# Feed-forward block in token halves, with FF2 computed by seven block products over pairs of token tiles

## What was changed

All 4,096 hidden columns are now computed by FF1 sets of seven products: 16 units (8 hidden ranges for each half of the tokens), 32 sets. FF2 also uses the seven-product scheme: for each pair of token tiles `j` and `j + 4` and each slab of 1,024 hidden columns, seven block products of four matmuls (`pair_prod`), 32 pairs in all. In step `s` the products of pair `s - 4` stand between those of FF1 set `s`; the last four pairs follow alone. The hidden activations of a half lie in `H`, in the part of `R` that held rows 8 to 15; those rows are stored in the output tensor `y` (`spill`) and read back (`fetch`) once the first half is finished. FF2 weights are loaded as whole slabs of 1,024 rows, and their three block sums, and those of the hidden blocks, are made on chip. `wd_tile` has nothing between its first eight tiles, reads its operand from `T`, and the `x` rows for its residual are loaded into `R`.

```diff
...
+    H = at("H", 16384, BF16, oR + 32 * KB)
+    HF = [at("HF%d" % k, 1536, BF16, oS3 + 10 * KB + 3 * KB * k) for k in range(2)]
+    F1 = [at("F1_%d" % k, 4096, BF16, o) for k, o in enumerate((oS2, oS2 + 8 * KB, oS4 + 4 * KB))]
+    W2 = [at("W2_%d" % k, 8192, BF16, o) for k, o in enumerate((oS0, oS1))]
+    W2T = [at("W2T%d" % k, 2048, BF16, o) for k, o in enumerate((oS4, oXA + 2 * KB, oS4 + 12 * KB))]
+    FT = at("FT", 6144, BF16, oG)
+    FX = at("FX", 3072, BF16, oG + 12 * KB)
...
+    arow = lambda i: R[:, i * 1024:(i + 1) * 1024]
+    frow = lambda i: R[:, (i % 8) * 1024:(i % 8 + 1) * 1024]
+    rrow = lambda i: R[:, ((i + 8) % 16) * 1024:((i + 8) % 16 + 1) * 1024]
...
-    FUNITS = range(12)
+    FUNITS = range(16)
...
+    PAIRS = range(32)
+    PRORD = "1563724"
+    PLAST = [(g + x, o) for g in (28, 30) for o in PRORD for x in range(2)]
+    POUT = {"1": (0, 0), "2": (0, 0), "5": (1, 1), "6": (0, 1), "3": (0, 1), "7": (1, 1),
+            "4": (1, 0)}
...
+    def pbanks(g):
+        if g >= 28:
+            return 2 * (g - 28), 2 * (g - 28) + 1
+        return g % 2, 1 - g % 2
+    def pbank(g, o):
+        return pbanks(g)[0 if o in "1674" else 1]
...
+        def pair_prod(g, o):
+            c, b = g // 4, pbank(g, o)
+            u0, u1 = ("f", 2 * c, 1, "21"), ("f", 2 * c + 1, 1, "21")
+            formed = lambda x: g_h.at((g, x)) if g >= 28 and x > 2 else v_h.at((g, x))
+            take(b)
+            if o == "1":
+                pe.wait_ge(*d_w2[w2s(c)].at(c))
+                pe.wait_ge(*a_ge.at(u0))
+                lhs, rhs = hblk(g, 0, 0), wquad(c, 0, 0)
+            elif o == "5":
+                pe.wait_ge(*v_w.at((c, 1)))
+                pe.wait_ge(*formed(1))
+                lhs, rhs = hsum(g, 1), wqsum(1)
+            elif o == "6":
+                pe.wait_ge(*v_w.at((c, 2)))
+                pe.wait_ge(*formed(2))
+                lhs, rhs = hsum(g, 2), wqsum(2)
+            elif o == "3":
+                pe.wait_ge(*formed(4))
+                lhs, rhs = hsum(g, 3), wquad(c, 1, 1)
+            elif o == "7":
+                pe.wait_ge(*formed(3))
+                pe.wait_ge(*g_wf.at((c, 3)))
+                lhs, rhs = hblk(g, 1, 0), wquad(c, 0, 1)
+            elif o == "2":
+                pe.wait_ge(*a_ge.at(u1))
+                lhs, rhs = hblk(g, 0, 1), wquad(c, 1, 0)
+            else:
+                pe.wait_ge(*g_wf.at((c, 4)))
+                lhs, rhs = hblk(g, 1, 1), wqsum(3)
+            start = o in "152"
+            for n in range(4):
+                mm = e.matmul(bank(b), lhs[:, n // 2, n % 2, :], rhs[:, n, :],
+                              start=start and n == 0, stop=n == 3, skip_group_check=not start)
+            mm.then_inc(*p_d((g, o)))
+            free[b] = v_f.at((g, o))
...
+        def ff_set(s):
+            k, q = s // 2, s % 2
+            p, u, X, g = k // 8, ("f", k, q), ubank(q), s - 4
...
+            def p1():
+                pe.wait_ge(*g_w.at(u))
+                take(X)
+                if q == 0 and p == 0:
+                    for c in range(4):
+                        pe.wait_ge(*a_h2.at((0, c)))
+                elif p == 1:
+                    pe.wait_ge(*a_h2.at(("B", 7)))
+                prod(X, A(0, 0), tok(p, 0, 0)).then_inc(*p_m(u + ("1",)))
...
+            for n, product in enumerate((p1, p5, p6, p2, p7, p3, p4)):
+                product()
+                if g >= 0:
+                    pair_prod(g, PRORD[n])
...
-        for hc in range(8):
-            ff1(0, hc)
-        for n in range(3):
-            for hc in range(8):
-                ff1(n + 1, hc)
-            for tile in range(4):
-                second(n, tile, 1, "f2_0")
-        for _, k, q in FSETS:
-            ff_set(k, q)
+        for s in range(32):
+            ff_set(s)
+        for g, o in PLAST:
+            pair_prod(g, o)
         for s in range(16):
             wd_tile(s)
-            if s < 8:
-                ff_last(s)
...
+        def late_ln(i):
             ve.wait_ge(*v_o.at(i))
-            ln_stats(32 + i, rrow(i))
-            neg_mean(32 + i)
+            ln_stats(32 + i, arow(i))
+            newton(32 + i)
...
+        def pair_read(g, o):
+            l, n = POUT[o]
+            j = g % 4
+            i = 8 * (g // 16) + j + 4 * l
+            r = frow(i)[:, n * 512:n * 512 + 512]
+            ve.wait_ge(*p_d.at((g, o)))
+            if o in "372":
+                ve.wait_ge(*v_f.at((g, {"3": "6", "7": "5", "2": "1"}[o])))
+            elif g % 16 < 4:
+                ve.wait_ge(*g_b2.at(i))
             else:
-                ve.wait_ge(*v_r.at(fdone(k - 1, t)))
-            e.tensor_tensor(rrow(i)[:, cols], rrow(i)[:, cols], bank(b, 2)[:, cols],
-                            ALU.add).then_inc(*v_r(f))
-        def ff_adds(f, n):
-            for x in fadds(f, n):
-                if f[0] == "b":
-                    half_second(*x)
+                ve.wait_ge(*v_f.at((g - 4, {"6": "3", "1": "2", "5": "7", "4": "4"}[o])))
...
+            e.tensor_tensor(r, r, bank(pbank(g, o)), ALU.add).then_inc(*v_f((g, o)))
...
+        def pair_form(g, x):
+            A = lambda l, u: hblk(g, l, u)
+            S1, S2, S4 = [hsum(g, n) for n in (1, 2, 3)]
+            k = 2 * (g // 4) + 1
+            if x == 1:
+                ve.wait_ge(*a_ge.at(("f", k, 1, "1")))
+                if g >= 2:
+                    ve.wait_ge(*p_d.at((g - 2, "3")))
+                e.tensor_tensor(S1, A(1, 0), A(1, 1), ALU.add).then_inc(*v_h((g, 1)))
+            elif x == 2:
+                ve.wait_ge(*v_h.at((g, 1)))
+                e.tensor_tensor(S2, S1, A(0, 0), ALU.subtract).then_inc(*v_h((g, 2)))
+            elif x == 3:
+                e.tensor_tensor(A(1, 0), A(0, 0), A(1, 0), ALU.subtract).then_inc(*v_h((g, 3)))
+            else:
+                ve.wait_ge(*a_ge.at(("f", k, 1, "21")))
+                ve.wait_ge(*v_h.at((g, 2)))
+                e.tensor_tensor(S4, A(0, 1), S2, ALU.subtract).then_inc(*v_h((g, 4)))
...
+        def down_form(c, x):
+            B = lambda u, n: wquad(c, u, n)
+            ve.wait_ge(*d_w2[w2s(c)].at(c))
+            if x == 1:
+                if c:
+                    ve.wait_ge(*p_d.at((4 * c - 1, "5")))
                 else:
-                    ff_add(x)
-        def ff_set(k, q):
+                    ve.wait_ge(*p_o.at(15))
+                e.tensor_tensor(wqsum(1), B(0, 1), B(0, 0), ALU.subtract).then_inc(*v_w((c, 1)))
...
+        def ff_set(s):
+            k, q, g = s // 2, s % 2, s - 4
             u, X = ("f", k, q), ubank(q)
-            CPq, CQq = fCP[q], fCQ[k // 6][q]
-            fill = ffillers(k, q)
-            ff_adds(fill[0], 0)
-            ff_adds(fill[1], 1)
+            j = g % 4
+            if g > 0:
+                pair_read(g - 1, "4")
+            if g >= 0:
+                if j == 0:
+                    for x in (1, 2, 3):
+                        pair_form(g, x)
+                pair_read(g, "1")
+                if j == 0:
+                    pair_form(g, 4)
+                if j < 3:
+                    pair_form(g + 1, 1)
+                pair_read(g, "5")
+                if j < 3:
+                    pair_form(g + 1, 2)
+                    pair_form(g + 1, 3)
+                else:
+                    down_form(g // 4 + 1, 1)
+                pair_read(g, "6")
+                if j < 3:
+                    pair_form(g + 1, 4)
+                else:
+                    down_form(g // 4 + 1, 2)
+                if s == 15:
+                    ff_token_sum(1, 1)
+                pair_read(g, "3")
+            elif s < 3:
+                late_ln(13 + s)
+            elif s == 3:
+                down_form(0, 1)
+            if s == 15:
+                ff_token_sum(1, 2)
             ve.wait_ge(*p_m.at(u + ("7",)))
             ve.wait_ge(*a_c.at(u + ("5",)))
-            e.tensor_tensor(CQq[:, :], bank(X), CQq[:, :], ALU.add).then_inc(*v_m(u + ("T",)))
+            e.tensor_tensor(fCQ[q][:, :], bank(X), fCQ[q][:, :], ALU.add).then_inc(*v_m(u + ("T",)))
+            if g >= 0:
+                pair_read(g, "7")
             ve.wait_ge(*p_m.at(u + ("3",)))
             ve.wait_ge(*a_c.at(u + ("2",)))
-            e.tensor_tensor(CPq[:, :], bank(X + 1, 2), CPq[:, :],
+            e.tensor_tensor(fCP[q][:, :], bank(X + 1, 2), fCP[q][:, :],
                             ALU.add).then_inc(*v_m(u + ("P",)))
-            ff_adds(fill[2], 2)
-            ff_adds(fill[3], 3)
+            if g >= 0:
+                pair_read(g, "2")
+            elif s == 3:
+                down_form(0, 2)
+            if s == 15:
+                ff_token_sum(1, 3)
+                ff_token_sum(1, 4)
...
+            if i >= 13:
+                ff_token_sum(0, i - 12)
+        ff_token_sum(0, 4)
+        for s in range(32):
+            ff_set(s)
+        pair_read(27, "4")
+        for g in (28, 29):
+            pair_form(g, 1)
+            pair_form(g, 2)
```

(245 more changed lines are left out.)

406 lines of the change are left out of this document (160 added, 246 removed).

## What the kernel has to compute

```python
def _L0_attn_ref(x, ...):
    h = layer_norm(x, ln1_g, ln1_b)
    q, k, v = heads(h @ wq), heads(h @ wk), heads(h @ wv)
    attn = linear_attn(q, k, v)                 # softmax over d for q, over tokens for k
    x = x + attn @ wo + bo
    h = layer_norm(x, ln2_g, ln2_b)
    x = x + jax.nn.gelu(h @ w_ff1 + b_ff1) @ w_ff2 + b_ff2
    return x @ w_d + b_d

x = _layernorm(x + _L0_attn_ref(x, ...))
x = _layernorm(x + _L0_ffn_ref(x, w_gate, w_up, w_down))   # silu(x wg) * (x wu) @ wd
```

## Baseline

| | before |
|---|---|
| median of 3 runs | 1335.59 us |
| profiled execution, device time | 1334.98 us |
| its span on the slowest core | 1333.1 us |
| TensorE busy | 1293.3 us (97%) |
| VectorE busy | 717.9 us (54%) |
| ScalarE busy | 498.3 us (37%) |
| GpSimd busy | 597.0 us (45%) |
| mean DMA traffic | 109 GB/s |
| granted TensorE clock, all cores | 0.995 to 0.998 |

### Profiler output for the unedited kernel

The page is one execution under the profiler, slowest core; times in us unless marked ns, Lnnn a source line. Parts: engine busy times, 40 slices in busy tenths (PEclk is TensorE's granted clock), DMA queues, the critical chain, the costliest instruction groups (busy, mean ns, idle before and its releaser), DMA issues.

```text
span 1333.1 us, 18805 instructions; the slowest of 8 cores (1327.1 to 1333.1 us)
## 1 busy us (share of the span) xinstructions
PE 1293.3 (97%) x6089; PEld 594.2 (45%) x6204; DVE 717.9 (54%) x1032; ACT 498.3 (37%) x920; POOL 597.0 (45%) x445
## 2 busy tenths in 40 slices
PE   5999999999999999999999999999999999999995
PEld 4444444445444444444444444444444444444442
DVE  5756775255832235554545467644355556654546
ACT  4733333122674123333333355431323232554234
POOL 0024431206566223444344337516567766675532
PEclk9999999999999999999999999999999999999998
DMA  8675453196974404644954769953123333243203
GB/s 197 186 150 111 91 96 68 31 193 219 143 119 67 76 0 55 104 64 71 160 86 64 108 167 216 210 149 100 26 71 95 95 95 96 95 145 109 66 29 126
DMA packets 145486, 145.00 MB, mean 109 GB/s; under 512 B 93296, under 2 KB 130416, under 8 KB 141680
## 3 DMA queue, kind: packets, MB, share of 16 engines
q1 hardware_dynamic: 125152, 97.34, 28.5%
q0 software_dynamic: 19952, 46.14, 20.8%
q10 hardware_dynamic: 288, 0.33, 0.1%
HBM read 152.70 MB, written 8.39 MB: 121 GB/s over the span
## 4 chain that ended last, share of the span: by engine, by line
PE 87%; DMA 5%; DVE 4%; ACT 2%; issue 2%; SPq 0%; DVEq 0%; ACTq 0%; POOLq 0%
PE PS L702 29%; PE PS L739 12%; PE PS L731 9%; PE PS L659 4%; PE PS L627 4%; PE PS L692 4%; PE PS L529 4%; PE PS L674 4%; PE PS L645 4%; PE PS L543 4%; PE PS L558 3%; PE PS L713 2%; PE PS L571 2%; DMA xsA<-xkv 2%; DMA xsB<-xkv 1%
## 5 line engine op out<-in xcount | busy, mean ns | idle before, releaser
L1163 DVE TENSOR_TENSOR R<-R,PS 128x1024 f32<-128x1024 f32 (+1 forms) x118 | 118.4, 1019 | 135.2 <-PE PS L739 134.9
L739 PE MATMUL PS<-F,GB 128*128 128x512 bf16 x755 | 180.1, 379 | 1.0 <-DVE R L1163 0.3
L1140 DVE SCALAR_TENSOR_TENSOR R<-PS,R 128x1024 f32<-128x1024 f32 x74 | 90.6, 1224 | 160.5 <-PE PS L731 160.0
L731 PE MATMUL PS<-WN,GB 128*128 128x512 bf16 x565 | 135.0, 379 | 0.6
L1855 POOL TENSOR_TENSOR FX<-F 128x512 bf16<-128x512 bf16 x24 | 27.7, 1153 | 210.8 <-DMA F<-wff 114.5
L1794 POOL TENSOR_TENSOR acc<-acc,Ering 128x1024 f32<-128x1024 f32 x31 | 66.1, 2133 | 110.7 <-ACT Ering L1484 108.3
L739 PEld LDWEIGHTS PS<-F,GB 128*128 128x128 bf16 x768 | 72.3, 98 | 94.1 <-issue 18.6
L529 PE MATMUL PS<-S,HT 128*128 128x512 bf16 x448 | 101.6, 379 | 1.3 <-ACT HT L1467 1.3
L1869 POOL TENSOR_TENSOR GB<-GB,CQ 128x512 bf16<-128x512 bf16 x20 | 23.3, 1164 | 146.3 <-DVE CQ L1213 146.3
L731 PEld LDWEIGHTS PS<-WN,GB 128*128 128x128 bf16 x576 | 54.6, 98 | 69.7 <-issue 10.1
L702 PE MATMUL PS<-T,F 128*128 128x512 bf16 x283 | 73.7, 379 | 0.3
(11 more groups left out here) (203 smaller groups left out, 2379.7 us busy)
## 6 DMA issues: line engine op xcount, KB each, us to landing
F<-wff POOLq DMA_DIRECT2D x24, 1024.0 KB, 16.2
WG<-wgT SPq DMA_DIRECT2D x10, 1024.0 KB, 10.2
WU<-wuT SPq DMA_DIRECT2D x10, 1024.0 KB, 12.4
WN<-wdT SPq DMA_DIRECT2D x10, 1024.0 KB, 7.5
xsA<-xkv SPq DMA_DIRECT2D x16, 512.0 KB, 5.9
xsB<-xkv SPq DMA_DIRECT2D x16, 512.0 KB, 4.5
R<-xkv SPq DMA_DIRECT2D x16, 512.0 KB, 9.7
xsD<-xkv SPq DMA_DIRECT2D x16, 512.0 KB, 4.3
```

The source lines that it names most:

```text
L731: mm = e.matmul(bank(hf), htile(k, hc, t), WN[k % 2][:, hc * 1024 + hf * 512:hc * 1024 + hf * 512 + 512], start=(hc == 0), stop=(hc == 3))
L739: mm = e.matmul(bank(b), htile(k, hc, t), F2[k % 2][:, hc * 1024 + hf * 512:hc * 1024 + hf * 512 + 512], start=(hc == 0), stop=(hc == 3))
L1140: e.scalar_tensor_tensor(rrow(i), bank(b, 2), S127 * S127, rrow(i), ALU.mult, ALU.add).then_inc(*v_r(f))
L1163: e.tensor_tensor(rrow(i)[:, cols], rrow(i)[:, cols], bank(b, 2)[:, cols], ALU.add).then_inc(*v_r(f))
```

## Expected

TensorE was taken to bound the kernel: 34.5 us of matmuls removed, less 3, 3, 9, 2 and 2 us given back, made 15.5 us gained and 1320 us, with 1306 to 1331 us in 8 of 10 cases.

## On the chip

Change in run time: +8.4%.

The changed kernel takes 1449.1 us (median of 4 runs) against 1335.6 us: 1.084 times the time before, 95% interval 1.081 to 1.087. It was forecast at 1320 us. Times here are medians of all runs of a kernel, and the ratios leave out runs in which one die was slowed, here one of 1543.1 us.

The account below looks back on a forecast made before the run.

Parts of the forecast that it names:

- The work removed: Feed-forward stage, FF1 and FF2: 160 fewer matmuls of 512 columns, so 34.5 us leave TensorE.
- The steady part: Feed-forward steps of 56 matmuls, 12.1 us: VectorE's near 8 us and GpSimd's sums both fit, no loss counted.
- the sum: Whole kernel: 34.5 - 3 - 3 - 9 - 2 - 2 = 15.5 us gained, giving 1320 us.
- The exit: w_d stage: the w_d load has only the last 24 us of block products to land in, costing about 2 us.
- The entry: Attention to first FF2 products: about 3 us for token sums, 8 to 10 us of stall for late FF1 unit 2.
- The token sums of the second half: Step 15: four added token sums of about 1.7 us each, expected to cost 3 us.
- The other side as named: 28 mixed steps each wait 0.9 us for VectorE's PSUM reads, plus 19 us at the edges: 1345 us; slower 0.08.

## Afterwards

### Why the prediction was wrong

**The work removed: right.** It was said that 160 matmuls of 0.216 us, 34.5 us, leave TensorE. TensorE's weight loads, one per matmul, fell by exactly 160, from 6,204 to 6,044.

**The steady part: the step that failed.** A step is one FF1 set and the seven FF2 products of one pair. It was said that VectorE's work of near 8 us and GpSimd's sums both fit into a step's 12.1 us of matmuls, and the sum had no term for it. Each engine's work was priced by the rows of an undisturbed instruction and the two were added up apart. In the middle of a slab of 1,024 hidden columns they did fit: 15 of the 28 steps have no wait, and 14 of these take 12.1 us. At the slab boundaries, worst at the first step of the second half's FF2, both engines summed SBUF operands at once, and VectorE's sums stood until GpSimd was done: 5.42 us and 14.14 us instead of 0.41. VectorE works in order, so the PSUM reads behind came late, and with two PSUM banks for all of a pair's products TensorE stood. This is the main cause of the measured outcome: the 28 mixed steps took 76.5 us more than their matmuls. With GpSimd's long sums and additions moved onto VectorE, 34 us of work more for it, the feed-forward stage fell from 491.6 to 430.2 us and the kernel from 1449.1 to 1394.9 us. With VectorE's sums only 8 columns wide it still took 1413.3 us, one such sum lasting 4.05 us beside GpSimd's and 0.15 us alone.

**The exit: wrong by far.** For the w_d stage about 2 us were allowed, for the w_d load alone. That load landed 0.2 us before it was needed; the queue of x rows and transposes was a term that the sum did not have. The stage took 47.2 us more than its matmuls, most of it in one wait of 31.15 us. The change issues two 2 MB weight loads just when SyncE has eight transposes and twelve x loads to do in one queue; an x row held it for 17.41 us and then a transpose for 25.36 us. With only those two loads issued later the kernel took 1414.8 us, 34 us less, and an x row still held the queue for 17.53 us beside the w_d and gate loads. With both this and the moved sums it took 1365.5 us. What holds the queue beside a bulk load was not tried apart. The Trainium skill, page "DMA: Bandwidth & Descriptors", section "Queues, rings and completion order", states that each DMA engine takes turns between its queues packet by packet; a DMA share above 1 at only 111 to 228 GB/s from 880 to 920 us fits that, and shows no more.

**The entry: right in kind, too small.** Between attention and the first step with FF2 products 12 us were allowed: 3 for token sums between the attention additions, 9 for weights of FF1 unit 2 that come late. It was 23 us. The first set waits 10.0 us; VectorE's wait of 5.3 us for GpSimd's scaling is one part of it. The wait for FF1 unit 2 was 3.2 us rather than 8 to 10. Taking that scaling forward, with the long sums moved and the bulk loads late, brought 1367.3 us, no gain over the 1365.4 us without it.

**The token sums of the second half: right in kind, too small.** Four such sums on VectorE in one step (step 15) were put at 3 us. Two of them met GpSimd's and took 5.07 and 5.58 us. The waits of this step and the next are 4.69 and 5.25 us, against 1.91 and 3.82, 2.21 and 3.81 us at the two slab boundaries before: some 4 us more. The two steps together take 38.3 us against 31.8 and 30.5, so with the clock it is some 7 us.

**The clock: not in the sum.** It was not said that stalls cost twice. Matmuls ran at 1.2 GHz after each longer wait, 1.87 instead of 1.03 us for a group of four, and over the span that cost some 28 us: on the slowest core busy time fell from 1300.7 to 1293.8 us although 34.5 us of matmuls had gone.

**The other side as named** was 0.9 us of waiting for VectorE's reads in each of 28 steps, 25 us, and 1345 us in all. The place was right and the form was not: no wait in most steps, up to 13 us in a few, some 54 us in all and then the clock. At 8% it had too little weight: VectorE is busy for 184 us longer (717.9 to 902.1 us, the standing still counted in) and GpSimd for 125 us, in a stage where TensorE waits for both.

What stays open: with the long sums moved and the two bulk loads late the kernel is still 64 us above the 1301 us that the fewer matmuls would give (1335.6 - 34.5). The feed-forward stage is 45.5 us over its bound, some 19 of them at the entry, and the w_d stage 21.9 us, where the kernel before is 4 us over for both. A later gate load and GpSimd's scaling taken forward each moved a wait without shortening the kernel.

### What to carry to other kernels

Before giving sums of SBUF operands to both VectorE and GpSimd, lay their instructions side by side in time: add GpSimd's duration to any VectorE instruction with two SBUF inputs that meets it, and look what stands behind in VectorE's queue. Long elementwise sums in bf16 belong on VectorE when it must be prompt: 2,048 columns took it 1.3 to 1.7 us, GpSimd 4.1 us. When a change takes filler work out from between tiles, list what is loaded in that stretch: the same megabytes must land in less time, and everything that shares a queue with a held transfer waits too.

### What was not expected of the hardware

- A VectorE sum waited not for one GpSimd instruction but for five in a row (4.06 + 9.21 us), 14.14 us for 512 columns. In other places they slowed each other: with the entry reordered, four GpSimd additions took 12.20 us instead of 9.21, and the VectorE sum of 2,048 columns beside them 3.34 us instead of 1.2 to 1.4.
- A transpose's issue held SyncE's queue for 25.36 us beside 4 MB of bulk loads, against 3.2 us in the same kernel once they had landed. An x row held it for 17.41 us.
- With a bulk load moved away from one wait, a longer one came: 12.4 us for w_d was gone, and 22.4 us for a transpose of x3 stood there.
